# Last graph layer: who copies the record of each macro into the gather's index buffer

## The diff under test

The record's copy moves from ScalarE to GpSimd. GpSimd makes it as two copies (the index column with integer type on both sides, and the two other columns), just ahead of the four gathers of the same macro, and then waits for its own signal. ScalarE has nothing left in this stage. VectorE waits for the same signal `rec` as before, which now comes from GpSimd and for macro `M+3` instead of for `M+4`.

```diff
             def record(e, m):
                 at = e.snap(m.index() * Q)
                 e.wait_ge(s["sum"], m.done(U))
-                A.activation(r_sb[:, m.u, :, 0:WD], all_d[:, bass.ds(at, Q), :], ACT.Copy).then_inc(s["rec"], 1)
+                G.tensor_copy(r_sb[:, m.u, :, 0].bitcast(I32), all_d[:, bass.ds(at, Q), 0].bitcast(I32))
+                G.tensor_copy(r_sb[:, m.u, :, 1:WD], all_d[:, bass.ds(at, Q), 1:WD]).then_inc(s["rec"], 1)
...
             def pool_a(e, m):
+                record(e, m)
                 e.wait_ge(s["rec"], m.done())
-                e.wait_ge(s["sum"], m.done(U))
                 e.sem_inc(S("s_gp"), 1)
                 for q in range(Q):
...
-            phase(sync=sync, gpsimd=pool, scalar=macro_loops(U, record, lambda e, M: record(e, M(U))),
-                  tensor=tensor, vector=dve)
+            phase(sync=sync, gpsimd=pool, tensor=tensor, vector=dve)
```

## What the kernel has to compute

```python
x = _layernorm(x + _L3_gnn_ref(x, src, dst, edge_weight, W1, b1, W2, b2), axis=-1)

def _L3_gnn_ref(embeddings, edge_src, edge_dst, edge_val, W1, b1, W2, b2):
    ego_emb = embeddings @ W1.T + b1
    messages = edge_val[:, None] * embeddings[edge_src]
    neighbor_emb = jax.ops.segment_sum(messages, edge_dst, num_segments=embeddings.shape[0])
    interaction_emb = neighbor_emb * embeddings
    side_emb = (neighbor_emb + interaction_emb) @ W2.T + b2
    out = ego_emb + side_emb
    out = jnp.where(out >= 0, out, LEAKY_SLOPE * out)
    norm = jnp.sqrt(jnp.sum(out * out, axis=1, keepdims=True))
    return out / jnp.maximum(norm, EPS)
```

## Where the time went without the edit

| | before |
|---|---|
| median time | 9521.21 us |
| profiled execution | 9495.18 us, span 9493.4 us |
| GpSimd busy in the whole span | 5887.4 us (62%) |
| gathers of the last layer (L2114) | 892, 845.2 us busy, 477.3 us idle before them |
| matmuls of the last layer (L2129) | 1760 instructions, 646.2 us busy, 674.1 us idle before them |
| one-hots (L2140) | 4 a macro, 0.34 us each in the median |
| additions to the accumulator (L2149) | 220, 92.3 us busy |
| ScalarE's copies of records (L2103) | 0.21 us each |

### Profiler output for the unedited kernel

How to read it: one execution, slowest core, us unless ns; L and a number is a source line. 1 busy time by engine, 2 the same in 40 slices (tenths; PEclk the granted TensorE clock), 3 DMA queues, 4 the chain that set the end, 5 groups by cost and what they waited for, 6 DMA issues and landing times. The chain is left out here.

```text
span 9493.4 us, 124299 instructions
## 1 busy us (share of the span) xinstructions
PE 5908.5 (62%) x26560; PEld 3683.2 (39%) x26561; DVE 5940.0 (63%) x16480; ACT 2474.4 (26%) x7477; POOL 5887.4 (62%) x5564
## 2 busy tenths in 40 slices
PE   2111145444444445447999997899999997445544
PEld 0000033333333333334444444566666664333333
DVE  4100066666666666656888888799999998222224
ACT  0000033333333333322333332244444443000000
POOL 5777655555555555555887785466666665666663
PEclk6555566766667666678999998899999998767676
DMA  1000032322322232322332334344444444333334
GB/s 65 1 10 12 21 88 80 84 80 79 84 82 80 81 84 80 79 63 66 84 85 85 84 85 52 107 123 124 125 125 123 125 125 101 91 89 92 89 91 55
DMA packets 405872, 777.60 MB, mean 82 GB/s; under 512 B 195938, under 2 KB 225356, under 8 KB 405196
## 3 DMA queue, kind: packets, MB, share of 16 engines
q0 software_dynamic: 279488, 712.60, 29.0%
q1 hardware_dynamic: 126348, 64.59, 2.4%
HBM read 736.75 MB, written 40.07 MB: 82 GB/s over the span
## 5 line engine op out<-in xcount | busy, mean ns | idle before, releaser
L495 POOL DMA_INDIRECT rec_s<-wts,rows x784 | 774.2, 988 | 1131.3 <-ACT rows L467 893.7
L1845 POOL DMA_INDIRECT gat<-y,rec_sb_s x892 | 1166.2, 1307 | 314.9 <-issue 288.2
L2114 POOL DMA_INDIRECT gat<-x,rec_sb_d x892 | 845.2, 948 | 477.3 <-issue 265.3
L1397 POOL DMA_INDIRECT gat<-kv,rec_sb_s x900 | 861.7, 957 | 398.5 <-issue 313.9
L2129 PE MATMUL ps<-gat,oh 128*128 128x256 f32 x1760 | 646.2, 536 | 674.1 <-DVE acc L2149 232.9
L968 POOL DMA_INDIRECT gat<-kv,rec_sb_d x896 | 857.9, 957 | 312.0 <-issue 291.7
L1593 DVE TENSOR_REDUCE small<-ps 128x2 f32<-128x1024 f32 x884 | 1041.7, 1216 | 4.7 <-PE ps L1461 3.1
L434 POOL DMA_INDIRECT rec_d<-small x784 | 814.4, 1039 | 337.9 <-issue 259.3
L1886 PE MATMUL ps<-big,oh 128*128 128x512 f32 x1760 | 947.3, 637 | 0.0
L990 PE MATMUL ps<-work,oh 128*128 128x128 bf16 x896 | 114.5, 268 | 1300.6 <-DVE oh L1156 1122.6
L1001 PE MATMUL ps<-qz,work 128*128 x1792 | 739.1, 584 | 143.2 <-issue 143.2
(11 more groups left out here) (279 smaller groups left out, 13343.8 us busy)
## 6 DMA issues: line engine op xcount, KB each, us to landing
gat<-kv,rec_sb_s POOLq DMA_INDIRECT x900
gat<-kv,rec_sb_d POOLq DMA_INDIRECT x896
rec_sb_s<-rec_s SPq DMA_DIRECT2D x448, 32.0 KB, 2.2
gat<-y,rec_sb_s POOLq DMA_INDIRECT x892
gat<-x,rec_sb_d POOLq DMA_INDIRECT x892
rec_d<-small POOLq DMA_INDIRECT x784
rec_s<-wts,rows POOLq DMA_INDIRECT x784
rec_s<-gat SPq DMA_DIRECT2D x4, 1808.0 KB, 16.8
```

The costliest lines, as they stand in the source:

```text
L495: e.indirect_dma_start(out=recs["s"], out_offset=bass.IndirectOffsetOnAxis(ap=pr[:, t:t + 1], axis=0), in_=rr[:, t, :], in_offset=None).th ...
L1397: e.indirect_dma_start(out=gat[:, m.u, q, :], out_offset=None, in_=table, in_offset=bass.IndirectOffsetOnAxis(ap=r_sb[:, m.u, q, 0:1].bitc ...
L1845: e.indirect_dma_start(out=rows_y[m.u][:, q, :], out_offset=None, in_=y1, in_offset=bass.IndirectOffsetOnAxis(ap=r_sb[:, m.u, q, 0:1].bitc ...
L2114: e.indirect_dma_start(out=gat[:, m.u, q, 0:D], out_offset=None, in_=x3, in_offset=bass.IndirectOffsetOnAxis(ap=r_sb[:, m.u, q, 0:1].bitca ...
```

## Measured

About level: a run takes 0.29% more time than it did.

The kernel after takes 9536.37 us, the median of 40 runs (9503.25 to 9548.93), against 9505.18 us for 40 runs of the kernel before (9484.86 to 9526.44). The ratio is 1.0029, with a 95% interval of 1.0024 to 1.0035: slower by 23 to 33 us.

A forecast was written before the change was run, and what follows sets the result against it. The prediction took GpSimd to bound the last layer: 4 x 0.95 + 3 x 0.30 + 1.05 + 0.35 + 0.80 = 6.90 us a macro, 1539 us against 1293, 246 us more. The sum gave 9767 us; it predicted 9760 us, between 9620 and 9860.

The forecast's parts named there:

- GpSimd sets the pace of the last layer: Last layer: GpSimd's 892 gathers take 1293 us, 5.80 us a macro; TensorE, VectorE and ScalarE are busy for less and follow.
- the gap ahead of the copies: Last layer, from a macro's last gather's end to GpSimd's first copy: 1.05 us, read from layer 2's attention.
- The two other terms: Last layer, each macro on GpSimd: 0.35 us for the pair of copies, 0.80 us from their end to the next gather.
- The prediction's milder case: Only 0.30 us pass ahead of GpSimd's copies: 6.15 us a macro in the last layer, 78 us more.
- the waits of before are absorbed: Last layer: with GpSimd slower, others' delays hide behind it; if some waits stay, up to 100 us come on top.
- The chance of 0.94 for slower: Whole kernel: chance given to a slower time, beside 0.03 for faster and 0.03 for within 0.2%.
- The strongest way to the other side: Both GpSimd turns cost 0.30 us, all ScalarE waits vanish: 5.65 us a macro, 33 us less, about 9490 us; faster had 0.03.

## Looking back

### Why the prediction was right on the side and wrong on the size

**Right: GpSimd sets the pace of the last layer, so its two copies cost time.** Measured, the kernel is 0.29% slower (0.24% to 0.35%). With the copies made twice it was 0.67% slower, and the gap between two macros' gathers grew from 1.11 to 1.36 us.

**The step that failed: the gap ahead of the copies.** The prediction took 1.05 us from the end of a macro's last gather to the first copy. It had read that from layer 2's attention, where a product of GpSimd stands between gathers, and said that part of it might be a wait for ScalarE, but took all of it as the price of the turn. The row named ScalarE as the releaser. Here, where no other engine is waited for, the copy starts in the moment in which the gather ends, 0.00 us. That the 1.05 us ahead of the product were a wait through and through is likely by this, but no run shows it, since the operation there is another. 223 x 1.05 = 234 us of the 246 us forecast were this term. The two other terms held: 0.35 us for the two copies against 0.32 us, and 0.80 us from the copies to the next gather against 0.79 us. The prediction's milder case, a gap of 0.30 us and 78 us more, lay at 9599 us, outside its own range, and was still too high.

**Right: the waits of before are absorbed.** Between the gathers of two macros GpSimd waited 172 us over the stage, and after the change each of the 222 gaps there is the plain 1.11 us. What the prediction did not have are 17 us inside the macros: some gaps of 2.0 us and gathers that take 957 ns instead of 948 ns on average.

**Luck: the side.** Without the term that failed the sum of the prediction gives 12 us more, and with all turns as measured (0.00, 0.32 and 0.79 us) 5.81 us a macro, 3 us more. The added gaps and the absorbed waits are nearly equal, and two thirds of the 25 us that are left are the 17 us inside the macros, which the prediction did not have. The chance of 0.94 for slower rested on the 234 us.

**The main cause of the measured outcome.** The change puts 0.81 us more between the gathers of two macros, on the engine that issues them and binds: 180 us. The kernel before lost nearly as much, 172 us, in another way: while gathers were issued with only 0.30 us between them, TensorE's signal that a sum was finished came late for 122 of 195 recorded signals, and VectorE's addition, which waits for it, started up to 15 us after the last matmul, until all engines waited on each other and GpSimd stopped for some 4 us. With the longer gap not one signal of 208 was late. So 180 us were added and 172 us given back, 17 us came on top inside the macros, and the gathers take 1318 us instead of 1293 us. It is the longer gap on GpSimd that frees the signals, and not that ScalarE's way is gone: with ScalarE's copy kept and two copies into an unused tile added on GpSimd the late signals vanished too (0 of 200) and the kernel was 0.44% slower (0.27% to 0.62%); with the record on VectorE and nothing on GpSimd they stayed (120 of 194) and the time did not change (ratio 0.9998 to 1.0021).

**What the waits of before hang on.** Not on TensorE's work: with bf16 matmuls, 1.03 us a macro, 81 of 135 signals were still late, and the kernel gained only 0.23%. Not on the bytes: with gathers of half rows 126 of 194 were late and it took the same time. A break in one macro of four does not free the signals: with two copies into an unused tile ahead of every fourth macro 101 of 188 stayed late and the time did not change (ratio 0.9985 to 1.0006). And it takes no operation on GpSimd: with a mere pause of 1.30 us in the median (1.62 us on average) in each macro 1 of 216 was late, at the price of 1.3% of the time. What in the chip holds the signals stays open, and so does whether the break in each macro frees them or the lower rate of the gathers.

**The strongest way to the other side** was that both turns cost 0.30 us and all waits vanish, for 33 us less. The first turn was cheaper than even that, 0.00 us, and the second was not: 0.79 us. Both together were 0.19 us dearer than assumed, 42 us over 223 macros, which is more than the 33 us.

### What to carry to other kernels

Before a gap in one stage is used as the price of an engine's turn, look at its releaser: if the row names another engine, the gap is an upper bound, and the price is in a stretch where nothing else is waited for. Where several engines wait in a ring behind gathers issued back to back, as here, their waits can be slack: work put on the issuing engine is paid from them first, and 180 us of added gaps cost 25 us. Read backwards, the same two kernels say that taking those 180 us off the issuing engine brings 25 us.

### What the runs showed of the hardware that was not expected

- Signals can arrive long after the instruction that sends them. For one macro of the kernel before, the last matmul ended at 8557.5 us and its signal is recorded 12.7 us later, while the next macro's matmuls had run and ended in between; ScalarE and VectorE, both waiting for it, started at 8570.35. In two such holds, this one and one at 8100.7 us, the signal came 1.2 and 2.8 us after the last gather in flight had landed.
- It goes with stretches of dense gathers, which is a comparison of stages and no experiment. In layer 0, whose gathers also follow each other at 1.25 to 1.3 us without other work on GpSimd, 109 of 223 signals of the score matmuls (L1001) were over 1 us late. In layer 1, where a gather takes 1.31 us on average (0.95 us in the median, and one or two of each four over 1.3 us), none of 215 of the matmuls at L1886 was, and in layer 2's attention, with GpSimd's product between the gathers, none of 193 of those at L1477.
- With bf16 matmuls in the last layer, VectorE's own register instructions were slow as well: 697 of some 1850 took over 0.5 us (mostly 0.70 us), where none did in the kernel before. This is idle time that the profile calls "issue", as in this kernel's waits (8100 to 9300 us):

```profile
DVE acc L2149 <- issue: 549.9, 113, 8.0
```

- Small copies on GpSimd overlap: each takes 0.19 us, but the next starts after 0.13 us, and a copy starts without a gap behind a gather, while a gather starts 0.79 us after a copy.
- TensorE worked at a lower clock after the change, where its matmuls come one macro at a time and not two macros at once after a stop: over 8100 to 9300 us the granted clock was 0.63 of full speed after and 0.70 before, and a matmul instruction of the stage took 596 ns against 536 ns on average. It cost nothing here, since none of the 222 gaps between GpSimd's macros is over 1.12 us.
